# A GRU and a Runge-Kutta chain on eight cores: order of the half sums on VectorE, and a second tanh tile

## Chip, cores and metric

One Trainium2 chip, all eight of its cores. Each core works on its own 8 rows of the batch and holds all weights; the cores do not talk to each other. The metric is the device time of the slowest core in microseconds.

## The reference

Two recurrences over T = 64 time steps, for a batch of 64 and a width of 512. The first is a GRU whose state `h` starts from `cond`; its states are added to `x`. The second integrates a pair (q, p) with a Runge-Kutta step of four stages, where that new `x` is the drive.

```python
def cell(h, x):                       # GRU
    gi = x @ W_ih + b_ih
    gh = h @ W_hh + b_hh
    i_r, i_z, i_n = jnp.split(gi, 3, axis=-1)
    h_r, h_z, h_n = jnp.split(gh, 3, axis=-1)
    r = sigmoid(i_r + h_r)
    z = sigmoid(i_z + h_z)
    n = jnp.tanh(i_n + r * h_n)
    return (1.0 - z) * n + z * h
...
def _derivative(q, p, drive, coupling, bias):
    i_couple = jnp.tanh(q) @ coupling.T
    dq = q - q ** 3 / 3.0 - p + drive + i_couple + bias
    dp = EPSILON * (q + ALPHA - BETA * p)
...
# four derivatives per step, each at a q that the one before gives;
# q and p are clipped to +-20 after the step; the output is x + q of every step
```

So each time step has seven products with a 512 x 512 matrix on a moving operand of only 8 columns: four couplings (one per stage, each needing the q of the stage before) and three gates.

## The kernel before

All values lie transposed: 512 features are 4 blocks of 128 partitions, and a [128, 32] tile holds 4 blocks x 8 batch rows. Half 0 of a tile is its first 16 columns (blocks 0 and 1), half 1 the other 16. Every float32 product is made from float16 pairs: an operand is split into a high part (`hi`) and a scaled rest (`lo`), TensorE multiplies the low weights with the high operand and the high weights with both, and VectorE joins the low sum and the high sum of the PSUM bank. The first half of outputs goes to bank `ps_rk[0]`, the second to `ps_rk[1]`.

The program is written out engine by engine; each engine runs its instructions in the order of the code, and semaphores (`wait_ge`, `then_inc`) tie them together. Nothing is reordered by a scheduler. Per time step t, four stages s = 0 to 3, and in between, for the next step u = t + 1, the three gates of the GRU:

- **TensorE** runs coupling(0), gate r, coupling(1), gate n, coupling(2), gate z, coupling(3), and in 36 of the 64 steps a projection of x (`project`) behind that. A coupling is 32 products: 16 with low weights (needing only the high tanh), then 16 with high weights (needing `th_lo_ready[0]`, and from the fifth one `th_lo_ready[1]`). `rk_done[0]` comes after the eighth high product, `rk_done[1]` after the last.
- **VectorE** ends a stage with `stage_low(a)` (low sum of half a plus `rest`, gives `low`) and `stage_end(a)` (high sum plus `low`, gives `q` of the next stage, `q_raw` in stage 3), for a = 0 and 1. All these are instructions of line 493 in the profile, as are the low sums of the gates. Then come `given`, the split `tanh_lo(a)` (line 508, with a short READ_ACCUMULATOR behind it that signals `th_lo_ready[a]`), `stage_part` (`part`, needs GpSimd's square `sq`), `stage_rest` (`rest`) and the gate work. In stage 3 that is `gate_z_low`, `gate_z_sum`, then `new_h_part` (`z_part`, from `z_tanh` and `h_minus_n`) and `new_h` (`h`). `drive` (`e`) opens the next step and needs `h` and `r_drift`.
- **ScalarE** makes, for each half of q, the high tanh (`th`, signals `th_hi_ready[a]`) and the full tanh into PSUM (`ps_th`, `th_ready[a]`); in stage 3 then `n_gate`, `z_tanh`, `b_drift`, `b_kept`.
- **GpSimd** squares q (`sq`, needs `q_ready[1]`), and in stage 3 then makes `b`, `h_minus_n` and `r_drift` (needs `b_drift`).

One tanh tile `th16` serves all stages: ScalarE may overwrite its half 0 as soon as `q_ready[0]` is there, and in the order before, q half 0 stands behind `stage_low(1)`, which itself waits for the last product that reads the tile.

## Time and profile before

| what | value |
|---|---|
| time, median of 3 runs | 475.05 us (474.42 to 476.56) |
| profiled execution, span of its slowest core (core 1) | 477.3 us |
| that span less the median of the runs | 2.2 us |
| spans of the eight cores | 472.3 to 477.3 us |
| busy: TensorE matmul, VectorE | 89%, 89% of the span |
| busy: GpSimd, ScalarE | 68%, 56% |
| granted TensorE clock, mean of core 1 | 0.974 |

The profiled execution is known by its span, and its time is taken as that span. Busy shares are averages over engines that take turns, and matmul ends are modelled, so 89% does not say that TensorE or VectorE is full. What a change is worth is read from the instructions one by one in a single time step. The rows below are from the step that ends near 379 us, in the middle part of the run, at full granted clock; all times in them are microseconds from the span's start, rounded to 0.01, and a row with x2 or x16 is that many equal instructions from the first start to the last end.

### The profile page before, as it was taken

The page shows a single profiled execution, that of the slowest core. Times are in us where ns is not written, and L with a number is a line of the kernel's source. Part 1 is how long each engine was busy: PE and PEld are TensorE (multiplying, and loading weights), DVE is VectorE, ACT ScalarE, POOL GpSimd, SP SyncE. Part 2 cuts the span into 40 slices and gives each one's busy share as a digit, 9 for nine tenths or more (in the row PEclk, how much of TensorE's full clock was granted, in tenths as well). Part 3 has the DMA queues.
Part 4 walks back from the last instruction along what each step waited for, and adds up shares of the span by engine and source line. Part 5 has one row for each costly group of instructions (what it writes and reads, how often), then busy time and mean ns, then how long its engine had stood idle before and what let it go on. Part 6 is the DMA issues. An engine that isn't in the chain of part 4 may idle for free.

```text
span 477.3 us, 37607 instructions; the slowest of 8 cores (472.3 to 477.3 us)
## 1 busy us (share of the span) xinstructions
PE 424.1 (89%) x14720; PEld 403.2 (84%) x14720; DVE 423.3 (89%) x3966; ACT 268.3 (56%) x1822; POOL 324.9 (68%) x1348
## 2 busy tenths in 40 slices
PE   1649899999998899999998999999999889988985
PEld 1549899998998899998998989999898888888984
DVE  3799999999899989998988999899898999998986
ACT  4775556555555555555555555555555555555552
POOL 0217777777677777776777777677677777777774
PEclk9959999999999999999999999999999999998997
DMA  8960000000000000000000000000000000000000
GB/s 204 297 211 7 5 11 5 11 5 5 12 5 12 5 10 6 5 11 7 10 5 11 5 5 11 5 10 7 11 5 12 5 4 13 5 10 6 10 5 8
DMA packets 6802, 11.90 MB, mean 25 GB/s; under 512 B 1504, under 2 KB 3552, under 8 KB 6624
## 3 DMA queue, kind: packets, MB, share of 16 engines
q1 hardware_dynamic: 6624, 9.50, 7.0%
q8 instruction: 115, 1.88, 1.7%
q14 instruction: 63, 0.52, 0.4%
HBM read 8.45 MB, written 1.05 MB: 20 GB/s over the span
## 4 chain that ended last, share of the span: by engine, by line
PE 66%; POOL 9%; DVE 8%; issue 6%; ACT 5%; SPq 3%; DMA 3%; DVEq 0%; POOLq 0%
PE ps_rk L254 38%; PE ps_rz L254 17%; PE ps_n L254 7%; PE ps_gi L316 3%; ACT th L416 3%; DVE low L493 3%; DMA whh_raw<-whh_in 3%; POOL b_sum L779 2%; PE ps_gi L318 2%; POOL b L872 1%; POOL h_minus_n L782 1%; POOL sq L804 1%; SPq L237 1%; POOL n_sum L779 1%; SPq L229 1%
## 5 line engine op out<-in xcount | busy, mean ns | idle before, releaser
L254 PE MATMUL ps_rk<-th,cpl_lo 128*128 128x32 f16 x4096 | 145.6, 177 | 26.2 <-ACT th L416 20.4
L254 PE MATMUL ps_rk<-th,cpl_hi 128*128 128x40 f16 x4096 | 154.3, 180 | 2.5 <-issue 1.9
L254 PEld LDWEIGHTS ps_rk<-th,cpl_lo 128*128 128x128 f16 x4096 | 122.6, 96 | 37.6 <-ACT th L416 31.0
L416 ACT ACTIVATE th<-q 128x16 f16<-128x16 f32 x384 | 79.5, 207 | 100.0 <-DVE q L493 93.7
L254 PEld LDWEIGHTS ps_rk<-th,cpl_hi 128*128 128x128 f16 x4096 | 128.1, 96 | 7.2 <-issue 3.2
L493 DVE SCALAR_TENSOR_TENSOR low<-ps_rk,rest 128x16 f32<-128x16 f32 x512 | 85.8, 172 | 22.6 <-POOL h_minus_n L782 10.1
L508 DVE CUSTOM_DVE_ANT_1 th<-ps_th,th 128x16 f16<-128x16 f32 x512 | 87.0, 170 | 11.3 <-ACT ps_th L418 2.4
L254 PE MATMUL ps_rz<-h,whh_lo 128*128 128x32 f16 x2032 | 72.0, 177 | 7.7 <-DVE gi L500 4.7
L254 PE MATMUL ps_rz<-h,whh_hi 128*128 128x40 f16 x2032 | 72.7, 180 | 2.0 <-issue 1.8
L804 POOL TENSOR_TENSOR sq<-q 128x32 f32<-128x32 f32 x192 | 49.1, 256 | 36.4 <-DVE q L493 31.5
L254 PEld LDWEIGHTS ps_rz<-h,whh_lo 128*128 128x128 f16 x2032 | 61.0, 96 | 8.6 <-issue 7.0
L418 ACT ACTIVATE ps_th<-q 128x16 f32<-128x16 f32 x384 | 64.2, 167 | 0.0
L254 PEld LDWEIGHTS ps_rz<-h,whh_hi 128*128 128x128 f16 x2032 | 61.1, 96 | 2.6 <-issue 2.4
L493 DVE SCALAR_TENSOR_TENSOR q<-ps_rk,low 128x16 f32<-128x16 f32 x384 | 55.6, 169 | 0.1
L508 DVE DVE_READ_ACCUMULATOR2_ANT unused_sums<- 128x1 f32 x612 | 50.0, 82 | 0.0
L779 POOL TENSOR_TENSOR b_sum<-b_sum,b_term 128x32 f32<-128x32 f32 x126 | 33.3, 265 | 16.2 <-ACT b_term L421 11.2
L804 POOL TENSOR_TENSOR sq<-q_raw 128x32 f32<-128x32 f32 x64 | 16.8, 262 | 38.1 <-DVE q_raw L493 21.7
L497 DVE SCALAR_TENSOR_TENSOR part<-sq,q 128x32 f32<-128x32 f32 x192 | 40.9, 213 | 0.2
L416 ACT ACTIVATE th<-q_raw 128x16 f16<-128x16 f32 x128 | 26.5, 207 | 21.1 <-DVE q_raw L493 21.1
L254 PE MATMUL ps_n<-h,whh_lo 128*128 128x32 f16 x1024 | 36.6, 177 | 1.7 <-DVE unused_sums L508 1.7
L407 ACT ACTIVATE r_tanh<-r_sum 128x32 f32<-128x32 f32 x64 | 14.7, 229 | 40.3 <-DVE r_sum L500 40.3
L254 PE MATMUL ps_n<-h,whh_hi 128*128 128x40 f16 x1024 | 36.9, 179 | 0.0
(93 smaller groups left out, 977.1 us busy)
## 6 DMA issues: line engine op xcount, KB each, us to landing
wih_raw<-wih_in SPq DMA_DIRECT2D x8, 384.0 KB, 9.1
whh_raw<-whh_in SPq DMA_DIRECT2D x8, 384.0 KB, 10.8
x<-x_in SPq DMA_DIRECT2D x4, 256.0 KB, 11.8
cpl_raw<-cpl_in SPq DMA_DIRECT2D x4, 256.0 KB, 12.3
out<-x SPq DMA_DIRECT2D x16, 64.0 KB, 1.6
q<-cond_in SPq DMA_DIRECT2D x1, 16.0 KB, 9.3
q_raw<-cond_in SPq DMA_DIRECT2D x1, 16.0 KB, 8.9
h<-cond_in SPq DMA_DIRECT2D x1, 16.0 KB, 9.0
```

What stands on the lines that cost most here:

```text
L229: sp.dma_start(half_of(wih_raw, i), half_of(wih_in, i)).then_inc(wih_loaded[i], 16)
L254: return nc.tensor.matmul(ps[:, i * W16:(i + 1) * W16 - start], weights[:, k, w_cols:w_cols + P], v16[:, k, start:W16], start=first, stop= ...
L316: nc.tensor.matmul(both, wih_hi[:, k, m * P:(m + 1) * P], x16[:, k, :, steps, :].rearrange("p c t b -> p c (t b)"), start=start, stop=Fals ...
L318: return nc.tensor.matmul(at, wih_lo[:, k, m * P:(m + 1) * P], x16[:, k, 1, steps, :].rearrange("p t b -> p (t b)"), start=False, stop=k = ...
L407: nc.scalar.activation(dst[:, :], src[:, :], ACT.Tanh, scale=scale).then_inc(done, 1)
L416: nc.scalar.activation(th16[:, blocks(a), HI], by_block(stage_input(s)[:, cols(a)]), ACT.Tanh, scale=-1.0).then_inc(th_hi_ready[a], 1)
L418: nc.scalar.activation(ps_th[a][:, 0:HB], stage_input(s)[:, cols(a)], ACT.Tanh).then_inc(th_ready[a], 1)
L493: nc.vector.scalar_tensor_tensor(out=dst, in0=a, scalar=c, in1=add, op0=ALU.mult, op1=op1).then_inc(done, 1)
L497: nc.vector.scalar_tensor_tensor(out=dst, in0=a, scalar=c, in1=factor, op0=ALU.add, op1=ALU.mult).then_inc(done, 1)
L508: return nc.vector.tensor_tensor_reduce(out=dst, in0=full, in1=minus_hi, scale=-SPLIT, scalar=0.0, op0=ALU.add, op1=ALU.add, accum_out=unu ...
L779: nc.gpsimd.tensor_tensor(dst, a, b_, ALU.add).then_inc(done, 1)
L804: nc.gpsimd.tensor_tensor(sq[:, :], src, src, ALU.mult).then_inc(sq_ready, 1)
```

## The change

In every stage, `stage_end` of half 0 moves ahead of `stage_low` of half 1. Since q half 0 can now be there while TensorE still reads the tanh of this stage, the tanh tile is held twice, even and odd stages apart. In stage 3 the split of tanh half 1 moves ahead of `gate_z_low`, and `stage_rest` ahead of `gate_z_sum`. The wait for `h_minus_n`, which stood at the first low sum of stage 3, moves to `z_part`. The diff, cut (the calls of `coupling_blocks` all get `s` as their first argument):

```diff
-        th16 = sb("th16", [P, K, W16], F16)
+        th16 = [sb("th16_even", [P, K, W16], F16), sb("th16_odd", [P, K, W16], F16)]
...
-            def coupling_blocks(w, ks, out_half, first=False, last=False):
+            def coupling_blocks(s, w, ks, out_half, first=False, last=False):
...
-                        mm = products(ps_rk[out_half], i, w, m * P, th16, k, first and i == 0 and k == ks[0],
+                        mm = products(ps_rk[out_half], i, w, m * P, th16[s % 2], k, first and i == 0 and k == ks[0],
...
-                nc.scalar.activation(th16[:, blocks(a), HI], by_block(stage_input(s)[:, cols(a)]), ACT.Tanh,
+                nc.scalar.activation(th16[s % 2][:, blocks(a), HI], by_block(stage_input(s)[:, cols(a)]), ACT.Tanh,
...
             def new_h_part(u):
 
                 dve.wait_ge(z_ready, u + 1)
+                dve.wait_ge(h_minus_n_ready, u + 1)
                 add_times(z_part[:, :], z_tanh[:, :], 1.0, h_minus_n[:, :], z_part_ready)
...
-                split_lo(th16[:, blocks(a), LO], by_block(ps_th[a][:, 0:HB]), th16[:, blocks(a), HI]).then_inc(th_lo_ready[a], 1)
+                split_lo(th16[s % 2][:, blocks(a), LO], by_block(ps_th[a][:, 0:HB]), th16[s % 2][:, blocks(a), HI]).then_inc(th_lo_ready[a], 1)
...
                 if a == 0:
                     dve.wait_ge(rest_ready, i + 1)
-                    if s == 3 and t + 1 < T:
-                        dve.wait_ge(h_minus_n_ready, t + 2)
...
                 stage_low(t, s, 0)
                 if filler:
                     filler()
+                stage_end(t, s, 0)
                 stage_low(t, s, 1)
-                stage_end(t, s, 0)
                 if filler2:
                     filler2()
                 stage_end(t, s, 1)
...
-            nc.vector.memset(th16[:, :, ZERO], 0.0)
+            nc.vector.memset(th16[0][:, :, ZERO], 0.0)
+            nc.vector.memset(th16[1][:, :, ZERO], 0.0)
...
-            dve.wait_ge(h_minus_n_ready, 1)
             new_h_part(0)
             new_h(0)
...
                 tanh_lo(t, 3, 0)
                 stage_part(t, 3)
+                tanh_lo(t, 3, 1)
                 if u < T:
                     gate_z_low(u)
-                tanh_lo(t, 3, 1)
+                stage_rest(t, 3)
                 if u < T:
                     gate_z_sum(u)
-                stage_rest(t, 3)
                 stage_low(t, 3, 0)
                 if u < T:
                     new_h_part(u)
+                stage_end(t, 3, 0)
                 stage_low(t, 3, 1)
-                stage_end(t, 3, 0)
                 if u < T:
                     new_h(u)
                 stage_end(t, 3, 1)
```

How this stands in the instruction order of VectorE. At the end of stage 0 of a middle step, before (`low` and `q` twice each are the halves 0 and 1):

```order
L493 SCALAR_TENSOR_TENSOR low<-ps_rk,rest 128x16 [waits rest_ready,rk_done0]
L493 SCALAR_TENSOR_TENSOR low<-ps_rk,rest 128x16 [waits rk_done1]
L493 SCALAR_TENSOR_TENSOR q<-ps_rk,low 128x16 [waits low_ready0]
L493 SCALAR_TENSOR_TENSOR q<-ps_rk,low 128x16 [waits low_ready1]
L638 SCALAR_TENSOR_TENSOR given<-y,given_base 128x32 [waits base1_ready]
```

and now:

```order
L493 SCALAR_TENSOR_TENSOR low<-ps_rk,rest 128x16 [waits rest_ready,rk_done0]
L493 SCALAR_TENSOR_TENSOR q<-ps_rk,low 128x16 [waits low_ready0]
L493 SCALAR_TENSOR_TENSOR low<-ps_rk,rest 128x16 [waits rk_done1]
L493 SCALAR_TENSOR_TENSOR q<-ps_rk,low 128x16 [waits low_ready1]
L637 SCALAR_TENSOR_TENSOR given<-y,given_base 128x32 [waits base1_ready]
```

Each q now follows the low sum of its own half directly; the wait named in the brackets is for that low sum. Stages 1 and 2 end in the same way (in stage 2 with n_reset behind the first low sum).

From `part` of stage 3 to the last half of `q_raw`, before (`th` with `ps_th` is the split; ISA of one column is its READ_ACCUMULATOR):

```order
L497 SCALAR_TENSOR_TENSOR part<-sq,q 128x32 [waits sq_ready]
L493 SCALAR_TENSOR_TENSOR z_low<-ps_rz,gi 128x32 [waits z_done]
L508 ISA th,unused_sums<-ps_th,th 128x2x8 [waits th_ready1]
L508 ISA unused_sums 128x1
L500 TENSOR_TENSOR z_sum<-ps_rz,z_low 128x32 [waits z_low_ready]
L493 SCALAR_TENSOR_TENSOR rest<-part,given 128x32 [waits part_ready]
L493 SCALAR_TENSOR_TENSOR low<-ps_rk,rest 128x16 [waits h_minus_n_ready,rest_ready,rk_done0]
L497 SCALAR_TENSOR_TENSOR z_part<-z_tanh,h_minus_n 128x32 [waits z_ready]
L493 SCALAR_TENSOR_TENSOR low<-ps_rk,rest 128x16 [waits rk_done1]
L493 SCALAR_TENSOR_TENSOR q_raw<-ps_rk,low 128x16 [waits low_ready0]
L493 SCALAR_TENSOR_TENSOR h<-z_part,n_gate 128x32 [waits z_part_ready]
L493 SCALAR_TENSOR_TENSOR q_raw<-ps_rk,low 128x16 [waits low_ready1]
```

and now:

```order
L497 SCALAR_TENSOR_TENSOR part<-sq,q 128x32 [waits sq_ready]
L508 ISA th_odd,unused_sums<-ps_th,th_odd 128x2x8 [waits th_ready1]
L508 ISA unused_sums 128x1
L493 SCALAR_TENSOR_TENSOR z_low<-ps_rz,gi 128x32 [waits z_done]
L493 SCALAR_TENSOR_TENSOR rest<-part,given 128x32 [waits part_ready]
L500 TENSOR_TENSOR z_sum<-ps_rz,z_low 128x32 [waits z_low_ready]
L493 SCALAR_TENSOR_TENSOR low<-ps_rk,rest 128x16 [waits rest_ready,rk_done0]
L497 SCALAR_TENSOR_TENSOR z_part<-z_tanh,h_minus_n 128x32 [waits h_minus_n_ready,z_ready]
L493 SCALAR_TENSOR_TENSOR q_raw<-ps_rk,low 128x16 [waits low_ready0]
L493 SCALAR_TENSOR_TENSOR low<-ps_rk,rest 128x16 [waits rk_done1]
L493 SCALAR_TENSOR_TENSOR h<-z_part,n_gate 128x32 [waits z_part_ready]
L493 SCALAR_TENSOR_TENSOR q_raw<-ps_rk,low 128x16 [waits low_ready1]
```

The split that waits for th_ready1 has moved ahead of z_low, rest ahead of z_sum, the wait for h_minus_n_ready from the first low sum to z_part, and the second low sum behind the first q_raw.

## Rows read from the trace of the kernel before

**Rows 1.** The page: span; chain that ended last, by engine.

```profile
span 477.3 us, 37607 instructions; the slowest of 8 cores (472.3 to 477.3 us)
...
PE 66%; POOL 9%; DVE 8%; issue 6%; ACT 5%; SPq 3%; DMA 3%; DVEq 0%; POOLq 0%
```

**Rows 2.** VectorE timeline, ends of stages 0 and 1: start, duration, instruction.

```profile
373.58 0.32 DVE L493 SCALAR_TENSOR_TENSOR low<-ps_rk,rest 128x16 f32<-128x16 f32 x2
373.82 0.29 DVE L493 SCALAR_TENSOR_TENSOR q<-ps_rk,low 128x16 f32<-128x16 f32 x2
...
374.46 0.23 DVE L497 SCALAR_TENSOR_TENSOR part<-sq,q 128x32 f32<-128x32 f32 x1
374.61 0.16 DVE L508 CUSTOM_DVE_ANT_1 th<-ps_th,th 128x16 f16<-128x16 f32 x1
374.70 0.08 DVE L508 DVE_READ_ACCUMULATOR2_ANT unused_sums<- 128x1 f32 x1
...
375.15 0.37 DVE L493 SCALAR_TENSOR_TENSOR low<-ps_rk,rest 128x16 f32<-128x16 f32 x2
375.43 0.29 DVE L493 SCALAR_TENSOR_TENSOR q<-ps_rk,low 128x16 f32<-128x16 f32 x2
```

**Rows 3.** GpSimd timeline, same step: start, duration, instruction.

```profile
374.19 0.24 POOL L804 TENSOR_TENSOR sq<-q 128x32 f32<-128x32 f32 x1
...
377.46 0.29 POOL L804 TENSOR_TENSOR sq<-q 128x32 f32<-128x32 f32 x1
...
378.23 0.28 POOL L782 TENSOR_TENSOR h_minus_n<-h,n_gate 128x32 f32<-128x32 f32 x1
378.76 0.27 POOL L779 TENSOR_TENSOR r_drift<-b_drift,half_x 128x32 f32<-128x32 f32 x1 [0.25 <-ACT b_drift L421]
```

**Rows 4.** TensorE weight loads, same step; in brackets the idle time before.

```profile
374.71 0.48 PEld L254 LDWEIGHTS ps_rk<-th,cpl_hi 128*128 128x128 f16 x16
...
377.96 0.63 PEld L254 LDWEIGHTS ps_rk<-th,cpl_hi 128*128 128x128 f16 x16
379.38 0.31 PEld L254 LDWEIGHTS ps_rk<-th,cpl_lo 128*128 128x128 f16 x9 [0.80 <-ACT th L416]
```

**Rows 5.** VectorE timeline, ends of stages 2 and 3.

```profile
372.54 0.19 DVE L493 SCALAR_TENSOR_TENSOR e<-h,r_drift 128x32 f32<-128x32 f32 x1
...
376.76 0.17 DVE L493 SCALAR_TENSOR_TENSOR low<-ps_rk,rest 128x16 f32<-128x16 f32 x1
...
377.01 0.16 DVE L493 SCALAR_TENSOR_TENSOR low<-ps_rk,rest 128x16 f32<-128x16 f32 x1
377.09 0.29 DVE L493 SCALAR_TENSOR_TENSOR q<-ps_rk,low 128x16 f32<-128x16 f32 x2
...
377.78 0.19 DVE L497 SCALAR_TENSOR_TENSOR part<-sq,q 128x32 f32<-128x32 f32 x1
377.89 0.18 DVE L493 SCALAR_TENSOR_TENSOR z_low<-ps_rz,gi 128x32 f32<-128x32 f32 x1
377.99 0.16 DVE L508 CUSTOM_DVE_ANT_1 th<-ps_th,th 128x16 f16<-128x16 f32 x1
...
378.11 0.19 DVE L500 TENSOR_TENSOR z_sum<-ps_rz,z_low 128x32 f32<-128x32 f32 x1
...
378.64 0.17 DVE L493 SCALAR_TENSOR_TENSOR low<-ps_rk,rest 128x16 f32<-128x16 f32 x1 [0.25 <-POOL h_minus_n L782]
378.74 0.18 DVE L497 SCALAR_TENSOR_TENSOR z_part<-z_tanh,h_minus_n 128x32 f32<-128x32 f32 x1
...
379.21 0.19 DVE L493 SCALAR_TENSOR_TENSOR e<-h,r_drift 128x32 f32<-128x32 f32 x1
```

**Rows 6.** Who waited for whom over the run: total us, times, longest.

```profile
DVE low L493 <- POOL h_minus_n L782: 10.1, 41, 0.2
```

**Rows 7.** ScalarE timeline, stage 3.

```profile
378.33 0.23 ACT L407 ACTIVATE z_tanh<-z_sum 128x32 f32<-128x32 f32 x1 [0.40 <-DVE z_sum L500]
378.47 0.21 ACT L421 ACTIVATE b_drift<-b 128x32 f32<-128x32 f32 x1
```

More of the change, by code:

```diff
@@ L271, in coupling @@
                 pe.wait_ge(th_hi_ready[0], i + 1)
-                coupling_blocks(lo, half0, 0, first=True)
+                coupling_blocks(s, lo, half0, 0, first=True)
                 if i > 0:
                     pe.wait_ge(q_ready[1], i)
-                coupling_blocks(lo, half0, 1, first=True)
+                coupling_blocks(s, lo, half0, 1, first=True)
                 pe.wait_ge(th_hi_ready[1], i + 1)
-                coupling_blocks(lo, half1, 0)
-                coupling_blocks(lo, half1, 1)
+                coupling_blocks(s, lo, half1, 0)
+                coupling_blocks(s, lo, half1, 1)
                 pe.wait_ge(th_lo_ready[0], i + 1)
-                coupling_blocks(hi, half0, 0)
+                coupling_blocks(s, hi, half0, 0)
                 pe.wait_ge(th_lo_ready[1], i + 1)
-                coupling_blocks(hi, half1, 0, last=True).then_inc(rk_done[0], 1)
-                coupling_blocks(hi, half0, 1)
-                coupling_blocks(hi, half1, 1, last=True).then_inc(rk_done[1], 1)
+                coupling_blocks(s, hi, half1, 0, last=True).then_inc(rk_done[0], 1)
+                coupling_blocks(s, hi, half0, 1)
+                coupling_blocks(s, hi, half1, 1, last=True).then_inc(rk_done[1], 1)
             def gate(u, gate_cols, ps, done):
```

## The prediction, made before the changed kernel ran

> **What bounds the kernel now.** I read the chain that ended last first: TensorE holds 66% of it and "issue" (time in which an engine waited for nothing the profile shows) 6% [rows 1]. The chain names the engine that ran last at each moment, though, so it hides how short the margins beside it are. A time step is 32 weight blocks, 16 low and 16 high, for each of four couplings and three gates; a gate stands behind the couplings of stages 0, 1 and 2, and none behind stage 3. A run of 16 high weight loads takes 0.48 us when nothing holds it [rows 4], so a gate (two such runs) covers some 0.8 to 0.9 us of the work of the other engines between two stages. It covers it just barely, and that is the point of the whole argument.
>
> Second view: the VectorE timeline around the stage ends, beside GpSimd's. Between stage 0 and 1 the reader should follow one thread. The second q half ends at 373.82 + 0.29 = 374.11 [rows 2]; the square starts at 374.19 and ends at 374.43 [rows 3]; `part` starts at 374.46, and behind it in VectorE's queue stands the split of tanh half 1, at 374.61, whose last piece ends at 374.78 [rows 2]. TensorE's high loads of stage 1 began at 374.71 [rows 4]; at 0.48/16 = 0.03 us each the fifth, which needs this split, is due at 374.83 at the latest. Some 0.03 to 0.05 us pass from the end of a producer to its consumer's start (square end 374.43, part 374.46), so the split frees it at 374.81 to 374.83. The margin is nothing. So **the thread is second half of q, square, part, tanh split 1, matmul, low**, and half 0 is not on it.
>
> Third view: stage 3. Its 16 high loads take 0.63 us where 0.48 is normal [rows 4]: 0.15 us of waiting for the split of half 1, because `z_low` stands ahead of it (377.89, then 377.99) [rows 5]. Then the first low sum waits 0.25 us, until `h_minus_n` ends at 378.23 + 0.28 = 378.51 [rows 3, 5]; over the run that wait came 41 times and 10.1 us [rows 6]. Then TensorE's loader stands idle 0.80 us until the tanh of q_raw is there [rows 4].
>
> **The price of a direct dependence on VectorE.** The edit in all stages sets `q` half 0 right behind its own low sum, and `q` half 1 right behind its own. Independent instructions of this size start 0.08 to 0.10 us apart: low 377.01, q half 0 377.09; low 378.64, z_part 378.74 [rows 5]. A dependent pair starts only when the first has ended, plus 0.03 to 0.04: `z_low` starts 377.89, ends 378.07, `z_sum` starts 378.11 [rows 5]. For a low sum of 0.17 that is 0.21 from start to start, not 0.09. Before, the other half's instruction filled that gap. The Trainium skill, page "VectorE: DVE Perf Modes", section "The DRAIN you can't avoid", says that the next op cannot issue until the pipe is empty and that a semaphore between chained ops costs nothing extra. By that the new order would cost no slot and would give rival A's time. This trace disagrees: overlapping starts at 0.08 to 0.10 against 0.22 where one waits for the other.
>
> **Part 1, stages 0 to 2.** Let L be the start of the first low sum. After: q half 0 at L+0.21, second low at L+0.295, q half 1 at L+0.505, ending at L+0.675.
> - Stage 0: L is 373.58, so the end moves to 374.255 from 374.11: **+0.15**. Both low sums had started by 373.73, since the pair takes 0.32 [rows 2].
> - Stage 1: L is 375.15, so 375.825; before, 375.43 + 0.29 = 375.72: **+0.10** [rows 2].
> - Stage 2: n_reset stands between and fills the first gap. q half 0 goes to the second low sum's old place, 377.01, low to 377.09, q half 1 to 377.30, ending 377.47; before, 377.09 + 0.29 = 377.38: **+0.09** [rows 5].
>
> q half 0 becomes 0.02 to 0.08 earlier. That buys nothing in stages 1 to 3, as TensorE is still in its gate. The late half 1 passes through square, part and split 1 unchanged, for GpSimd's square starts 0.08 after q's end (374.11 to 374.19) and nothing delays it otherwise. Without cover, stage 1's and stage 2's low sums come 0.15 and 0.10 later. I take the margin at stage 2 as nothing too, since the same instructions stand on the same path there and L follows L by about the same time (373.58, 375.15, 376.76) [rows 2, 5].
>
> **Part 2, stage 3 and the way to the next step.** Everything here starts from the square, which moves by Part 1's 0.09 from 377.46 to 377.55 [rows 3]; it had stood both behind q and behind GpSimd's previous add, so this shift is full. `part` moves from 377.78 to 377.87. Split 1 comes right behind it: 377.98, where it was 377.99 [rows 5]. **The reordering of stage 3 gains just what the late q takes**: the matmuls and the first low sum's data come at the old time. `z_low` is now behind the split (378.08), `z_sum` 0.22 later (378.30, was 378.11), and with it `z_tanh` moves from 378.33 to 378.52, `b_drift` from 378.47 to 378.66 [rows 5, 7], and GpSimd's `r_drift` from 378.76 to 378.95, ending 379.22 [rows 3]. Two things then wait:
> - `z_part` needs z_tanh, which ends 378.75, so it starts at 378.79 (was 378.74) [rows 5]. `h_minus_n`, 0.09 later too, ends at 378.60 and no longer decides. So moving that wait frees the low sum (from 378.64 to about 378.53) and gives nothing, as q half 0 is queued behind z_part. q_raw half 1, last in its queue, starts at 378.79 + 0.09 + 0.085 + 0.21 = 379.18; before, one slot of 0.11 ahead of `e`, at 379.10.
> - `e` comes one slot after that q_raw (379.29), and needs r_drift: it starts between 379.26 and 379.32; it was 379.21 [rows 5]. That is +0.05 to +0.11. Behind `e` on VectorE are the clip, both tanh splits, part, rest, hidden_lo and the first low sum of stage 0, which is one unbroken queue.
>
> q_raw half 0 starts at 378.79 + 0.09 = 378.88, where three slots behind the first low sum gave about 378.92: some 0.03 earlier, and so is the first matmul of the next step. TensorE then waits for half 1 instead. I take **+0.10** for this part, with 0 and 0.12 as ends: 0 if r_drift is hidden and half 0 pays back.
>
> The second tanh tile adds one memset before the first weights have come and no instruction per step. It is what permits half 0 of q ahead of the second sum. I cost it at nothing; loading from another address has no price in any row.
>
> **Sum.** 0.15 + 0.10 + 0.10 = 0.35 us per step, for 63 step-to-step passages: +22 us. In part of the steps another delay covers some of it, mostly TensorE's gaps in "issue" (6% of 477 us is 29 us, of which each hides at most the shift of its own stage) [rows 1]. I estimate 2 us so covered. +20 us on the profiled execution's span of 477.3 [rows 1] is 497; that span lies 2.2 above the median of the runs, 475.05, so the predicted time is 495.
>
> **Rivals.**
> A, faster: half 0 is what counts, and half 1 keeps its slots. TensorE's first wait of a step is for half 0's tanh, 0.80 us long [rows 4], and 0.15 us is lost at split 1 in stage 3. If dependent instructions followed each other at 0.09, the split gains 0.10 and q_raw half 0 one slot more, 0.09 at most: 0.10 to 0.19 per step, 6 to 12 us, so about 466. It decides if q half 1 ends no later than L+0.53 in stage 0. Against it: the 0.22 above, and that stage 1's thread goes through half 1. Chance 0.07. This is also what the rule of the Trainium skill named above would make of the change.
> B, no change: the late half 1 is covered in stages 0 to 2 by a margin I have misread, at least 0.15 us of it. Then stage 3's split does gain 0.10 and z_sum and r_drift lose 0.10 against it: 474 to 478. Against it: the fifth high load has 0.03 us or less. Chance 0.07.
> C, a smaller loss: Part 2 comes out at nothing and the gaps absorb more. 0.25 x 63 = 16, less 4 to 6: 485 to 487. This is within my range.
>
> **How the numbers follow.** The forecast, C included, has 0.86. Its lower end is C, 485; its upper end takes 0.15 + 0.10 + 0.12 and 0.03 for slots I have counted too short, 0.40 x 63 = 25, with nothing covered and 2 us of spread: 502. A and B lie outside, 0.14 together. This measurement tells about 0.5% (2.4 us) from no change. B splits: 0.04 within, 0.03 slower. So faster 0.07, same 0.04, slower 0.89.
>
> **What would show it.** In the new profile: the pair low, q half 0 starting 0.21 apart in stages 0 and 1, and q half 1 ending 0.67 to 0.68 after L; 16 high loads of stages 1 and 2 taking 0.60 and 0.55 instead of 0.48, waiting for the VectorE split; those of stage 3 still about 0.63; no wait of low for h_minus_n, but one of z_part for z_tanh; `e` after r_drift; a step of about 7.0 us where an undisturbed one is about 6.7 (379.21 here, less the same row a step earlier at 372.54) [rows 5]. I am wrong if q half 1 does not end later, or if TensorE has margin at its fifth high load, or if the first low sum of stage 0 is led by half 0 after all.

## The result: 2.7% slower, 488.22 us

| | median | runs |
|---|---|---|
| before | 475.27 us | 474.42 to 476.56, 4 runs |
| changed | 488.22 us | 488.06 to 488.44, 4 runs |
| ratio | 1.0268 | 95% interval 1.0248 to 1.0288 |

The forecast was 495 (485 to 502): the side holds, and so does the price of a late half in stages 0 and 1; the size was 20 us against 13 measured, because the term for stages 2 and 3 did not come. The profiled execution of the changed kernel took 488.17 us, with a span of 486.4 on its slowest core.

The page of the changed kernel, its span and the chain by engine, against [rows 1]:

```profile
span 486.4 us, 37671 instructions; the slowest of 8 cores (484.2 to 486.4 us)
...
PE 72%; DVE 12%; issue 3%; ACT 3%; SPq 3%; DMA 3%; POOL 2%; POOLq 0%; DVEq 0%
```

Now the same places as before the change. All rows are of a middle step without projection, from the span's start. First VectorE at the end of stage 0, then `part` and split 1 of stage 1, which answer to [rows 2]:

```profile
387.01 0.17 DVE L493 SCALAR_TENSOR_TENSOR low<-ps_rk,rest 128x16 f32<-128x16 f32 x1
387.22 0.17 DVE L493 SCALAR_TENSOR_TENSOR q<-ps_rk,low 128x16 f32<-128x16 f32 x1
387.31 0.16 DVE L493 SCALAR_TENSOR_TENSOR low<-ps_rk,rest 128x16 f32<-128x16 f32 x1
387.51 0.17 DVE L493 SCALAR_TENSOR_TENSOR q<-ps_rk,low 128x16 f32<-128x16 f32 x1
...
388.04 0.22 DVE L497 SCALAR_TENSOR_TENSOR part<-sq,q 128x32 f32<-128x32 f32 x1
388.18 0.16 DVE L508 CUSTOM_DVE_ANT_1 th_odd<-ps_th,th_odd 128x16 f16<-128x16 f32 x1
```

Each q starts 0.21 and 0.20 us after the low sum of its own half (387.01 to 387.22, 387.31 to 387.51). The first low sum started at L = 387.01 and the second q half ends at 387.51 + 0.17 = 387.68, L + 0.67; in [rows 2] it ended at L + 0.53. `part` and the split follow: the split starts at L + 1.17, where it had been L + 1.03.

GpSimd in the same step (square of stage 1; square, h_minus_n and r_drift of stage 3), answering to [rows 3]:

```profile
387.76 0.24 POOL L803 TENSOR_TENSOR sq<-q 128x32 f32<-128x32 f32 x1 [0.21 <-DVE q L493]
...
391.17 0.25 POOL L803 TENSOR_TENSOR sq<-q 128x32 f32<-128x32 f32 x1
...
391.90 0.25 POOL L781 TENSOR_TENSOR h_minus_n<-h,n_gate 128x32 f32<-128x32 f32 x1
392.52 0.25 POOL L778 TENSOR_TENSOR r_drift<-b_drift,half_x 128x32 f32<-128x32 f32 x1 [0.37 <-ACT b_drift L421]
```

The square of stage 1 starts 0.08 after the q that it needs, as before, but that q is later, and the square starts at L + 0.75 instead of L + 0.61. The split of half 1 needs something else as well, ScalarE's full tanh of the same q half:

```profile
387.84 0.17 ACT L418 ACTIVATE ps_th<-q 128x16 f32<-128x16 f32 x1
```

It ends at 388.01, 0.17 before the split starts (388.18). The square ends at 388.00 and `part`, which stands ahead of the split, starts at 388.04. So the road over the square is the one that holds the split, as the prediction had it.

TensorE's 16 high weight loads in stages 1, 2 and 3, and the first loads of the next step, answering to [rows 4]:

```profile
388.18 0.59 PEld L254 LDWEIGHTS ps_rk<-th_odd,cpl_hi 128*128 128x128 f16 x16
...
389.90 0.57 PEld L254 LDWEIGHTS ps_rk<-th_even,cpl_hi 128*128 128x128 f16 x16
...
391.61 0.55 PEld L254 LDWEIGHTS ps_rk<-th_odd,cpl_hi 128*128 128x128 f16 x16
392.93 0.56 PEld L254 LDWEIGHTS ps_rk<-th_even,cpl_lo 128*128 128x128 f16 x16 [0.78 <-ACT th_even L416]
```

The loads of stage 1 now take 0.59 us and those of stage 2 0.57, where 0.48 is a run without a wait; stage 3 takes 0.55, where it had 0.63. So TensorE waits among its high loads in two more stages and a bit less in the third. In stage 1 that is 0.11 of the 0.15 us; the other 0.04 is lost ahead of it, in the 16 low loads, which take 0.52 and start the high ones at L + 1.17 instead of L + 1.13. The wait ahead of the next step has hardly changed, 0.78 for 0.80, and the low loads behind it now take 0.56: part of what q_raw half 0 gains is spent waiting for half 1, as forecast.

VectorE at the ends of stages 2 and 3, answering to [rows 5]:

```profile
390.43 0.17 DVE L493 SCALAR_TENSOR_TENSOR low<-ps_rk,rest 128x16 f32<-128x16 f32 x1
390.51 0.18 DVE L497 SCALAR_TENSOR_TENSOR n_reset<-r_tanh,n_hidden 128x32 f32<-128x32 f32 x1
390.63 0.17 DVE L493 SCALAR_TENSOR_TENSOR q<-ps_rk,low 128x16 f32<-128x16 f32 x1
390.72 0.17 DVE L493 SCALAR_TENSOR_TENSOR low<-ps_rk,rest 128x16 f32<-128x16 f32 x1
390.92 0.17 DVE L493 SCALAR_TENSOR_TENSOR q<-ps_rk,low 128x16 f32<-128x16 f32 x1
...
391.45 0.19 DVE L497 SCALAR_TENSOR_TENSOR part<-sq,q 128x32 f32<-128x32 f32 x1
391.56 0.17 DVE L508 CUSTOM_DVE_ANT_1 th_odd<-ps_th,th_odd 128x16 f16<-128x16 f32 x1
...
391.87 0.19 DVE L500 TENSOR_TENSOR z_sum<-ps_rz,z_low 128x32 f32<-128x32 f32 x1
392.10 0.17 DVE L493 SCALAR_TENSOR_TENSOR low<-ps_rk,rest 128x16 f32<-128x16 f32 x1
392.36 0.19 DVE L497 SCALAR_TENSOR_TENSOR z_part<-z_tanh,h_minus_n 128x32 f32<-128x32 f32 x1
...
392.88 0.19 DVE L493 SCALAR_TENSOR_TENSOR e<-h,r_drift 128x32 f32<-128x32 f32 x1
```

and ScalarE beside it, answering to [rows 7]:

```profile
392.10 0.23 ACT L407 ACTIVATE z_tanh<-z_sum 128x32 f32<-128x32 f32 x1 [0.53 <-DVE z_sum L500]
392.23 0.21 ACT L421 ACTIVATE b_drift<-b 128x32 f32<-128x32 f32 x1
```

Here is what I had not forecast. n_reset takes 0.18 us where it had taken 0.24, so stage 2's second q half starts at 390.92, L + 0.49 (L = 390.43), not L + 0.54. The square takes 0.25, not 0.29. `part` of stage 3 starts at 391.45, L + 1.02: exactly where [rows 5] has it (377.78 - 376.76). All of stage 3 is then some 0.10 earlier than I had worked out: the split at L + 1.13 instead of the old L + 1.23, `z_sum` at L + 1.44 instead of L + 1.35, `z_tanh` at L + 1.67 instead of 1.57. The first low sum of stage 3 no longer waits for h_minus_n ([rows 6] had 41 such waits); z_part waits instead for z_tanh, which ends at 392.33, and starts at 392.36. And `e`, which closes the step, starts at L + 2.45 (392.88), exactly as before (379.21 - 376.76), where I had it 0.05 to 0.11 later.

**The intervals.** The start of a stage's first low sum is a good mark, since it is the meeting point of TensorE and VectorE. These are medians over the steps 3 to 61 of all eight cores, in us, read from the profiled execution of each kernel; "sum" is the sum of the four medians, an undisturbed step. The executions are from several chips (see below), but an interval that an edit leaves alone comes out alike on all (1 to 2 in the old order is 1.608 to 1.610):

| kernel | 0 to 1 | 1 to 2 | 2 to 3 | 3 to 0 | sum |
|---|---|---|---|---|---|
| before | 1.565 | 1.610 | 1.890 | 1.621 | 6.686 |
| changed | 1.713 | 1.704 | 1.675 | 1.816 | 6.908 |
| stage 3 alone | 1.555 | 1.608 | 1.678 | 1.816 | 6.657 |
| halves 0 to 2, stage 3 old | 1.712 | 1.706 | 1.888 | 1.622 | 6.928 |
| halves 0, stage 3 old | 1.711 | 1.608 | 1.893 | 1.622 | 6.834 |
| halves 0, stage 3 new | 1.715 | 1.609 | 1.677 | 1.816 | 6.817 |
| halves 1, stage 3 new | 1.555 | 1.703 | 1.597 | 1.805 | 6.660 |
| halves 2, stage 3 new | 1.556 | 1.608 | 1.716 | 1.816 | 6.696 |
| halves 1 and 2, stage 3 new | 1.557 | 1.707 | 1.678 | 1.816 | 6.758 |
| z_low first | 1.564 | 1.609 | 1.719 | 1.651 | 6.543 |

For the change: +0.148, +0.094, -0.215, +0.195, together +0.222 us. Times 63 that is 14.0 us, against 12.95 measured. For the other kernels of the table, too, 63 times such a difference is within 2 us of the time measured, except for the one with z_low first, where it is 4.6 us too much.

### The profile page after: what moved, and what is told of

Same layout as the page of the kernel before. It is cut to its first block, busy times and chain, and to the rows that moved or that the text cites. A ratio compares the mean times of both kernels' runs of the same rounds, so it can differ in the third digit from the quotient of the medians.

```text
span 486.4 us, 37671 instructions; the slowest of 8 cores (484.2 to 486.4 us)
## 1 busy us (share of the span) xinstructions
PE 440.4 (91%) x14720; PEld 415.9 (85%) x14720; DVE 435.8 (90%) x3967; ACT 288.1 (59%) x1822; POOL 320.4 (66%) x1348
## 4 chain that ended last, share of the span: by engine, by line
PE 72%; DVE 12%; issue 3%; ACT 3%; SPq 3%; DMA 3%; POOL 2%; POOLq 0%; DVEq 0%
PE ps_rk L254 42%; PE ps_rz L254 15%; PE ps_n L254 10%; DMA cpl_raw<-cpl_in 3%; PE ps_gi L316 3%; DVE q L493 2%; DVE low L493 2%; POOL sq L803 2%; ACT z_tanh L407 2%; PE ps_gi L318 1%; ACT th_even L416 1%; DVE part L497 1%; DVE z_part L497 1%; SPq L237 1%; SPq L229 1%
## 5 line engine op out<-in xcount | busy, mean ns | idle before, releaser
L416 ACT ACTIVATE th_odd<-q 128x16 f16<-128x16 f32 x256 | 55.3, 216 | 86.3 <-DVE q L493 86.3
L254 PE MATMUL ps_rk<-th_even,cpl_lo 128*128 128x32 f16 x2048 | 78.2, 178 | 23.2 <-ACT th_even L416 18.1
L254 PEld LDWEIGHTS ps_rk<-th_even,cpl_lo 128*128 128x128 f16 x2048 | 64.8, 96 | 35.5 <-ACT th_even L416 29.2
L254 PE MATMUL ps_rk<-th_odd,cpl_hi 128*128 128x40 f16 x2048 | 85.4, 181 | 1.2 <-issue 0.4
L254 PE MATMUL ps_rk<-th_even,cpl_hi 128*128 128x40 f16 x2048 | 78.6, 181 | 0.2
L254 PE MATMUL ps_rk<-th_odd,cpl_lo 128*128 128x32 f16 x2048 | 75.0, 177 | 1.3 <-ACT th_odd L416 1.1
L254 PEld LDWEIGHTS ps_rk<-th_odd,cpl_hi 128*128 128x128 f16 x2048 | 69.0, 96 | 6.9 <-issue 1.1
L254 PEld LDWEIGHTS ps_rk<-th_even,cpl_hi 128*128 128x128 f16 x2048 | 65.5, 96 | 2.6 <-DVE unused_sums L508 0.3
L254 PEld LDWEIGHTS ps_rk<-th_odd,cpl_lo 128*128 128x128 f16 x2048 | 64.2, 96 | 1.9 <-ACT th_odd L416 1.5
L508 DVE CUSTOM_DVE_ANT_1 th_even<-ps_th,th_even 128x16 f16<-128x16 f32 x256 | 42.9, 168 | 1.2 <-issue 0.2
```

The costliest lines, as they stand in the source:

```text
L254: return nc.tensor.matmul(ps[:, i * W16:(i + 1) * W16 - start], weights[:, k, w_cols:w_cols + P], v16[:, k, start:W16], start=first, stop= ...
L416: nc.scalar.activation(th16[s % 2][:, blocks(a), HI], by_block(stage_input(s)[:, cols(a)]), ACT.Tanh, scale=-1.0).then_inc(th_hi_ready[a], 1)
L508: return nc.vector.tensor_tensor_reduce(out=dst, in0=full, in1=minus_hi, scale=-SPLIT, scalar=0.0, op0=ALU.add, op1=ALU.add, accum_out=unu ...
```

## The experiments

Kernels that ran in one set share a chip and its runs of the kernel before. The sets did not all run on the same chip, and the kernel before took 475.0 and 475.3 in two sets, 480.3 and 479.3 in two others; so ratios are compared, not microseconds of different sets.

### 1. The parts apart

**Stage 3 alone.** The changed kernel with the halves of stages 0 to 2 put back:

```diff
-                stage_end(t, s, 0)
                 stage_low(t, s, 1)
+                stage_end(t, s, 0)
```

> Only the stage 3 part of the change: stages 0 to 2 end in the old order (both low sums, then both halves of q); stage 3 has the split of half 1 ahead of z_low, rest ahead of z_sum, the wait for h_minus_n at z_part and q_raw half 0 ahead of the second low sum. Late-half theory (the loss is made in stages 0 to 2, one direct low-to-q dependence at a time, and stage 3 comes out even because z_sum and with it r_drift move back as far as the split moves forward): the first low sum of stage 3 is free of h_minus_n, the 16 high loads of stage 3 take about 0.55 us instead of 0.63, e still waits for r_drift; the time is that of before within 2 us, 473 to 477. Rival, stage 3 reordering is what loses (about 0.10 per step as the prediction had it): 480 to 483. Rival, the stage 3 reordering gains its 0.10 us of the split in full: 467 to 470.

Measured: 474.04 us against 474.97, ratio 0.9987 (0.9970 to 1.0003). VectorE: first low sum of stage 2, first low sum and z_part of stage 3.

```profile
406.56 0.17 DVE L493 SCALAR_TENSOR_TENSOR low<-ps_rk,rest 128x16 f32<-128x16 f32 x1
...
408.24 0.17 DVE L493 SCALAR_TENSOR_TENSOR low<-ps_rk,rest 128x16 f32<-128x16 f32 x1
408.50 0.19 DVE L497 SCALAR_TENSOR_TENSOR z_part<-z_tanh,h_minus_n 128x32 f32<-128x32 f32 x1
```

The low sum of stage 3 comes 1.68 after that of stage 2 instead of 1.88, and z_part 0.26 behind it instead of 0.10. What the low sum wins, z_part waits away: interval 2 to 3 falls by 0.21, 3 to 0 grows by 0.20. The 16 high loads of stage 3 take 0.52 us, where I expected about 0.55. The late-half theory had said even, and it is even.

**Halves of stages 0 to 2 alone**, stage 3 and its wait in the old order:

```diff
-                dve.wait_ge(h_minus_n_ready, u + 1)
                 add_times(z_part[:, :], z_tanh[:, :], 1.0, h_minus_n[:, :], z_part_ready)
...
                     dve.wait_ge(rest_ready, i + 1)
+                    if s == 3 and t + 1 < T:
+                        dve.wait_ge(h_minus_n_ready, t + 2)
...
-                tanh_lo(t, 3, 1)
                 if u < T:
                     gate_z_low(u)
-                stage_rest(t, 3)
+                tanh_lo(t, 3, 1)
                 if u < T:
                     gate_z_sum(u)
+                stage_rest(t, 3)
...
-                stage_end(t, 3, 0)
                 stage_low(t, 3, 1)
+                stage_end(t, 3, 0)
```

> The other part alone: q half 0 ahead of the second low sum in stages 0, 1 and 2, tanh tile twice; stage 3 wholly in the old order with its wait for h_minus_n at the first low sum. Late-half theory: 0.147 + 0.092 us per step in stages 0 and 1 as the trace of the changed kernel shows, near nothing in stage 2, so 0.24 x 63 = 15 us on 475: 488 to 491. Rival, the stage 3 reordering loses 0.10 per step and the halves less: 481 to 484.

Measured: 489.53 us, ratio 1.0309 (1.0281 to 1.0338). The whole loss is here, and the rival (stage 3 loses 0.10 per step) falls.

**Halves of stage 0 alone**, with half 0 first in `stage_ends` only where `s == 0`:

```diff
-                stage_end(t, s, 0)
-                stage_low(t, s, 1)
+                if s == 0:
+                    stage_end(t, s, 0)
+                    stage_low(t, s, 1)
+                else:
+                    stage_low(t, s, 1)
+                    stage_end(t, s, 0)
```

> The changed kernel with stages 1 and 2 back in the old order of halves, so that of the three early stages only stage 0 has q half 0 ahead of the second low sum. Late-half theory: the first low sum of stage 1 comes 1.71 us after that of stage 0 (1.56 before), that of stage 2 again 1.61 after it; 0.147 x 63 = 9.3 us above the kernel with stage 3 alone: 483 to 485. Rival, the loss is spread over all waits and does not add up stage by stage: the time is nearer the changed kernel, 487 to 489, or nearer before, 477.

The kernel that ran differs from this text: its stage 3, with the wait, was in the old order, so it compares with before. Measured: 482.77 us, ratio 1.0168 (1.0141 to 1.0196), just under the 483 to 485 expected. The step is 0.148 longer than before, all of it between stages 0 and 1. Run again as meant, in a later set:

> The changed kernel with stages 1 and 2 in the old order of halves: q half 0 first in stage 0 only, stage 3 as changed. (The run meant for this had stage 3 in its old order.) Late-half theory: the four intervals between first low sums are 1.71, 1.61, 1.68 and 1.82 us, 0.15 per step over the kernel with stage 3 alone, and the terms add: 7 to 9 us above that kernel, a ratio of 1.014 to 1.019 to before. Rival: stage 0's delay too is met by a margin once stage 3 is new, as stage 1's was: 1.000 to 1.005.

Measured: 486.07 us against 479.3, ratio 1.0119 (1.0062 to 1.0176). The intervals are 1.715, 1.609, 1.677 and 1.816 as expected, 0.160 per step over stage 3 alone. The ratio's middle is below the 1.014 to 1.019 that I expected, its interval reaches into it and not into the rival's.

**Stage 3 with the halves in the old order**, so that low, z_part, low, q_raw, h, q_raw follow each other (the edit against the kernel with stage 3 alone):

```diff
                     new_h_part(u)
-                stage_end(t, 3, 0)
                 stage_low(t, 3, 1)
+                stage_end(t, 3, 0)
```

> The stage 3 queue of the change (split ahead of z_low, rest ahead of z_sum, wait for h_minus_n at z_part), but low, z_part, low, q_raw, h, q_raw as before, and stages 0 to 2 in the old order. Late-half theory: q_raw half 1 ends where it does with the new order because in stage 3 h fills the gap behind the second low sum; half 0 comes 0.09 us later and is not on the path, so the time is that of the kernel with stage 3 alone within 1.5 us, 473 to 477. Rival, q_raw half 0 leads the next step: 5 us (0.085 x 63) above that kernel.

Measured: 474.09 us, ratio 0.9983 (0.9967 to 0.9999): the same as stage 3 alone. In stage 3 half 0 ahead costs nothing and gains nothing. That it costs nothing fits the order of the queue, in which `h` fills the gap behind the second low sum.

### 2. Stages 1 and 2 apart, and together

The edit is that of "Halves of stage 0 alone" with another condition, which is `s == 1`, then `s == 2`, then `s in (1, 2)`; stage 3 as changed:

```diff
-                stage_end(t, s, 0)
-                stage_low(t, s, 1)
+                if s == 1:
...
```

> The changed kernel with q half 0 ahead of the second low sum in stages 1 and 3 only, stages 0 and 2 in the old order. Late-half theory: +0.097 us per step over the kernel with stage 3 alone (474.0), 6 us, so 479 to 481. If instead the term of stage 1 is what the three early stages together gave beyond stage 0 (5.4 us for stages 1 and 2), the number is 479.5 and stage 2 has nothing left.

Measured: 475.44 us against 475.27, ratio 1.0002 (0.9991 to 1.0013). The expectation missed: stage 1's 0.095 is there (1.703), but the next interval gives back 0.081 (1.597 for 1.678). VectorE: first low sum and n_reset of stage 2, part of stage 3; then GpSimd's square.

```profile
374.19 0.17 DVE L493 SCALAR_TENSOR_TENSOR low<-ps_rk,rest 128x16 f32<-128x16 f32 x1
374.28 0.18 DVE L497 SCALAR_TENSOR_TENSOR n_reset<-r_tanh,n_hidden 128x32 f32<-128x32 f32 x1
...
375.13 0.19 DVE L497 SCALAR_TENSOR_TENSOR part<-sq,q 128x32 f32<-128x32 f32 x1
```

```profile
374.84 0.25 POOL L807 TENSOR_TENSOR sq<-q 128x32 f32<-128x32 f32 x1
```

Counted from L = 374.19, the square starts at L + 0.65 and takes 0.25, and part stands at L + 0.94, where before has L + 0.70, 0.29 and L + 1.02. n_reset takes 0.18.

> The same with stages 2 and 3 only. Two theories of why stage 2 added nothing at the part of stage 3 in the changed kernel: (a) GpSimd's two b sums came later against n_reset there (because stages 0 and 1 had moved everything else), n_reset took 0.18 instead of 0.24 us and the square 0.25 instead of 0.29, which gave back what the late half cost; then, with stages 0 and 1 in the old order, the overlap is as before, n_reset takes 0.24 again, part of stage 3 comes 0.09 later against the first low sum of stage 2, and the time is 478.5 to 480; (b) stage 2 has a margin of its own, whatever the others do: then 474 to 475.5.

Measured: 476.83 us, ratio 1.0035 (1.0021 to 1.0049), between the two theories. The same rows:

```profile
407.88 0.17 DVE L493 SCALAR_TENSOR_TENSOR low<-ps_rk,rest 128x16 f32<-128x16 f32 x1
407.97 0.24 DVE L497 SCALAR_TENSOR_TENSOR n_reset<-r_tanh,n_hidden 128x32 f32<-128x32 f32 x1
...
408.94 0.19 DVE L497 SCALAR_TENSOR_TENSOR part<-sq,q 128x32 f32<-128x32 f32 x1
```

```profile
408.66 0.25 POOL L807 TENSOR_TENSOR sq<-q 128x32 f32<-128x32 f32 x1
```

n_reset takes 0.24 again, as (a) said, and the square starts at L + 0.78, the full 0.08 later. But the square still takes 0.25: b_raw (408.62) starts 0.04 ahead of it here and no longer together with it. So (a) had two savings where only one comes with it, and 0.04 of the 0.08 reach part (L + 1.06). Then both together:

> q half 0 first in stages 1, 2 and 3, stage 0 in the old order. Stage 1 alone cost 0.3% and stage 2 alone 0.5% against the kernel with stage 3 alone. Queue theory: before the square of stage 3 stand VectorE's late half and GpSimd's own queue (b_sum, b_sum, q_sum, n_sum), which starts from the q of stage 2 and not from its low sums; each of the two changes moves only one of the two paths far, the two together move both, so their costs do more than add: intervals 1.555, 1.70, 1.68, 1.82, 0.09 to 0.10 us per step, 5 to 6 us, ratio to before 1.008 to 1.012. Rival, plain sum of the two: 0.04 per step plus nothing, ratio 1.004 to 1.006.

Measured: 482.62 us against 479.3, ratio 1.0056 (1.0030 to 1.0081). The step is as the queue theory said: 1.557, 1.707, 1.678, 1.816, which is 0.101 over stage 3 alone, while the two single changes give 0.003 and 0.039. The time is lower than I expected from it (1.008 to 1.012): it lies where the plain sum has it (1.004 to 1.006). So only the intervals speak for the queue theory, and the times of the runs alone would be explained by two costs that add.

What the intervals and rows say: the square of stage 3 has two ways to be late, VectorE's second q half of stage 2, and the sums on GpSimd, which begin from the q that stage 2 starts from and not from its low sums. Delay only the low sums (stage 1 alone) and GpSimd's sums run clear of n_reset, which becomes shorter, so that half of the delay is won back there, and the rest at the square. Delay only the q half (stage 2 alone) and the square is won back. With both, the two savings are spent once and stage 2's own 0.09 is just covered by them.

### 3. Is the square's length really b_raw's doing?

One instruction of the kernel before moved:

```diff
-                if u < T:
-                    end_b(t)
                 tanh_lo(t, 3, 0)
+                if u < T:
+                    end_b(t)
```

> The kernel before with one VectorE instruction moved: b_raw of stage 3 behind the first tanh split, so that it no longer starts with GpSimd's square. A test of the theory that the square took 0.29 us and not 0.25 because b_raw read the on-chip memory beside it: then the square takes 0.25 here and part of stage 3 starts 0.04 earlier against the first low sum of stage 2 (0.99 instead of 1.03). Rival, the length of the square comes from elsewhere: it stays 0.29. b, h_minus_n and r_drift start later, by up to 0.15 us per step, so that the time may well rise, up to 484.

Measured: 486.25 us against 480.29, ratio 1.0122 (1.0060 to 1.0184), from two runs; the interval 2 to 3 grew from 1.890 to 2.008 us, the kind of loss expected from the later b. VectorE's b_raw and GpSimd's square:

```profile
379.89 0.19 DVE L493 SCALAR_TENSOR_TENSOR b_raw<-q,b_sum 128x32 f32<-128x32 f32 x1
```

```profile
379.64 0.24 POOL L804 TENSOR_TENSOR sq<-q 128x32 f32<-128x32 f32 x1
```

The square takes 0.24 when b_raw starts 0.25 later. Its length is shown to be the other engine's doing. The kernel before shows the same by itself, over the steps 3 to 61 of all eight cores: in the 370 steps in which b_raw started within 0.01 us of the square, the square took 0.29 in the median; in 61 steps b_raw had started some 0.04 earlier, still overlapping it, and it took 0.25; in 24 steps b_raw came over 0.3 later, and it took 0.24. So not the overlap as such is dear, but starting at the same moment. The second half of the expectation missed: part did not come earlier (L + 1.06), since b_raw now stands directly ahead of it in the queue. For n_reset no instruction was moved, and the evidence is the distance in time: over 64 steps its median is 237 ns before and 181 ns after, where b_sum starts 0.06 ahead of n_reset in the first and 0.18 ahead in the second. Within the kernel before, again over all eight cores, n_reset took 0.24 in the 391 steps with 0.05 to 0.07 between them and 0.18 in the 58 with 0.14 or more. Of before and of after, min, median and max in ns:

```profile
L497 DVE SCALAR_TENSOR_TENSOR n_reset<-r_tanh,n_hidden x64: 181/237/259, 32.7 to 465.3; 128x32 f32<-128x32 f32 x64
```

```profile
L497 DVE SCALAR_TENSOR_TENSOR n_reset<-r_tanh,n_hidden x64: 174/181/267, 33.7 to 474.4; 128x32 f32<-128x32 f32 x64
```

The Trainium skill, page "SBUF — State Buffer", section "Who interferes with whom", says that a VectorE instruction with two inputs in SBUF contends with a GpSimd instruction that reads SBUF, and calls the shared ports an exclusive lock. The pairs here are of that kind, and the trace agrees that one of the two becomes longer, by 0.04 to 0.06 us. It does not show that one waits until the other has ended: the square and b_raw start within 0.01 us of each other and end 0.29 and 0.19 later, not 0.25 + 0.19.

### 4. A version that beats both

Since z_sum, z_tanh and z_part set the end of stage 3, z_low can use the hole in which VectorE waits for the tanh of half 1. From the kernel before, one tanh tile, all halves in the old order, the wait for h_minus_n at z_part:

```diff
                 tanh_lo(t, 3, 0)
-                stage_part(t, 3)
                 if u < T:
                     gate_z_low(u)
                 tanh_lo(t, 3, 1)
+                stage_part(t, 3)
                 if u < T:
                     gate_z_sum(u)
                 stage_rest(t, 3)
```

> The kernel before (old order of halves in all stages, one tanh tile), with the wait for h_minus_n at z_part, and in stage 3 the order split 0, z_low, split 1, part, z_sum, rest: z_low in the hole in which VectorE waits for the tanh of half 1, part behind the split. Theory that the first gap of stage 3 is now set by z_sum, z_tanh, z_part and by r_drift: z_sum comes 0.13 us earlier than in the kernel with stage 3 alone, and all behind it, 0.13 x 63 = 8 us: 465 to 468. Rival, another chain (h_minus_n, or the last matmuls of coupling 3) takes over at once: 472 to 474.

Measured: **470.89 us against 475.27, ratio 0.9905 (0.9883 to 0.9928)**. It beats both kernels; the gain is 4.4 us and not 7 to 10, between the theory's 465 to 468 and the rival's 472 to 474. VectorE, from the first low sum of stage 2 (then z_low, split 1, part, z_sum, rest, low and z_part of stage 3):

```profile
363.84 0.17 DVE L493 SCALAR_TENSOR_TENSOR low<-ps_rk,rest 128x16 f32<-128x16 f32 x1
...
364.84 0.19 DVE L493 SCALAR_TENSOR_TENSOR z_low<-ps_rz,gi 128x32 f32<-128x32 f32 x1
364.95 0.17 DVE L508 CUSTOM_DVE_ANT_1 th<-ps_th,th 128x16 f16<-128x16 f32 x1
...
365.04 0.19 DVE L497 SCALAR_TENSOR_TENSOR part<-sq,q 128x32 f32<-128x32 f32 x1
365.14 0.18 DVE L500 TENSOR_TENSOR z_sum<-ps_rz,z_low 128x32 f32<-128x32 f32 x1
365.26 0.19 DVE L493 SCALAR_TENSOR_TENSOR rest<-part,given 128x32 f32<-128x32 f32 x1
365.56 0.17 DVE L493 SCALAR_TENSOR_TENSOR low<-ps_rk,rest 128x16 f32<-128x16 f32 x1
365.67 0.19 DVE L497 SCALAR_TENSOR_TENSOR z_part<-z_tanh,h_minus_n 128x32 f32<-128x32 f32 x1
```

z_low has gone ahead of the split, z_sum starts at L + 1.30 (L + 1.35 before, L + 1.44 with the changed stage 3), and z_part at L + 1.83 instead of L + 1.98. `rest`, now last, ends at 365.45 and the low sum follows at 365.56: a step is 0.143 shorter than before in the median, 9.0 us over 63. Half of that arrives. The medians are of undisturbed steps; the mean of this kernel's steps is 0.160 above the sum of its medians, against 0.138 for before, so the means differ by 0.121, 7.6 us. The profiled execution of before was itself some 4 us slower than its median run (see "Span and median" below), which leaves some 4 us, as measured. By this reckoning this kernel's steps are disturbed more than those of a median run of before; by what is open.

> The same with b_drift ahead of z_tanh on ScalarE, so that r_drift on GpSimd no longer stands behind z_tanh. If e waits for r_drift in the kernel with z_low first, this gives 0.02 to 0.04 us per step, 1 to 2.5 us less; if e waits for q_raw's queue, nothing. Rival: b comes too late and z_tanh waits for it, 1 to 3 us more.

Measured: 471.02 us, ratio 0.9906 (0.9891 to 0.9921): nothing, so e does not wait for r_drift there. In the kernel with z_low first r_drift had ended at 366.04 and h at 366.12, and e started at 366.16. The edit on ScalarE:

```diff
+                    act.wait_ge(b_ready, u + 1)
+                    times(b_drift[:, :], b[:, :], -HALF / BETA, b_drift_ready)
                     gate_tanh(u, z_tanh, z_sum, z_sum_ready, z_ready, 0.5)
-                    old_b(u)
+                    times(b_kept[:, :], b[:, :], B_KEPT, b_kept_ready)
```

One step more of the same on the kernel with z_low first, z_sum ahead of part too:

```diff
                 tanh_lo(t, 3, 1)
-                stage_part(t, 3)
                 if u < T:
                     gate_z_sum(u)
+                stage_part(t, 3)
                 stage_rest(t, 3)
```

> The kernel with z_low first, and now z_sum ahead of part as well: split 0, z_low, split 1, z_sum, part, rest. z_sum starts 0.09 us earlier against the first low sum of stage 2 (1.21 instead of 1.30), z_tanh and r_drift with it; z_part is then held by h_minus_n, whose end at 1.73 stays, so it gains 0.02 to 0.06. Theory: undisturbed steps 0.02 to 0.06 us shorter, 1 to 4 us less, 467 to 470, less whatever TensorE's gaps without a cause in the profile take back. Rival: rest, now last, holds the first low sum of stage 3: no gain or up to 2 us more.

Measured: 482.26 us against 480.29, ratio 1.0030 (1.0007 to 1.0053). The rival has the cause and too small a price: against the 0.9905 of the kernel with z_low first this is 1.3%, some 6 us, where it said up to 2. Here part and rest follow each other with no instruction between:

```profile
373.41 0.19 DVE L500 TENSOR_TENSOR z_sum<-ps_rz,z_low 128x32 f32<-128x32 f32 x1
373.52 0.18 DVE L497 SCALAR_TENSOR_TENSOR part<-sq,q 128x32 f32<-128x32 f32 x1
373.74 0.22 DVE L493 SCALAR_TENSOR_TENSOR rest<-part,given 128x32 f32<-128x32 f32 x1
374.06 0.17 DVE L493 SCALAR_TENSOR_TENSOR low<-ps_rk,rest 128x16 f32<-128x16 f32 x1
```

z_sum at 373.41, part at 373.52; rest must wait for part's end and starts 0.22 behind it, and the first low sum waits for rest and starts at 374.06 (interval 2 to 3 is 1.875, where the kernel with z_low first has 1.719). There, rest also starts 0.22 behind part (365.04 to 365.26), but z_sum stands in between and costs no time of its own; here z_sum stands ahead, pushes part back, and the gap is empty. It is the same price as in the change itself: a direct dependence on VectorE, with nothing in between.

## Why the prediction was right in its side and too large

- **Bound by the thread through half 1.** Right. Stage 0's late half moved the next low sum by 0.146 to 0.160 us with nothing absorbed, in four kernels (1.711 to 1.715 for 1.555 to 1.565).
- **Price of a direct dependence, 0.21 instead of 0.09.** Right: 0.21 and 0.20 in the rows above. Stage 0: 0.15 forecast, 0.148 measured. Stage 1: 0.10 forecast, 0.094 measured. The Trainium skill, page "VectorE: DVE Perf Modes", section "The DRAIN you can't avoid", says of a chain of copies that a semaphore behind each costs nothing extra; instructions of this size do not bear that out, 0.21 against 0.09. The same section says that a next instruction that is not held starts earlier, with which the starts 0.08 to 0.10 apart agree; the prediction left this sentence out, so rival A followed from half of the section only.
- **Stage 2, +0.09 at the square, "this shift is full".** This step failed. The second q half moved by 0.04 from the low sum and part not at all (L + 1.02 in both), and the 16 high loads of stage 3 fell to 0.55 where I had left them at 0.63. I had taken the durations of n_reset (0.24) and of the square (0.29) as theirs; they were those of instructions that met one on the other engine, and the change moved the meetings. That the two savings just cover stage 2's cost is chance, not design: in stage 2 alone only one of them comes, and part is 0.04 later.
- **Part 2, +0.10 per step.** Failed through the step above: the sum of intervals 2 to 3 and 3 to 0 changed by -0.02, as -0.215 + 0.195. This one term is 0.12 x 63 = 7.6 us too large, against a miss of 7.0. Inside it, the claims on order held: the split's gain went to waiting, the first low sum was freed of h_minus_n and gained nothing, z_part took over the wait for z_tanh. But the split did gain its 0.10 against [rows 5], where I had it gain 0.01, and z_sum lost 0.09 instead of 0.19. `e` lost nothing. That it stands "after r_drift" is not shown: r_drift ended 0.11 us before it and h 0.06.
- **2 us covered by gaps.** 14.0 from the medians against 12.95 measured is 1.1. In the two profiled executions "issue" fell from 6% to 3% of the chain, and the weight loads' gaps named "issue" for ps_rk fell, before first, then changed:

```profile
PEld ps_rk L254 <- issue: 6.4, 18, 0.6
```

```profile
PEld ps_rk L254 <- issue: 1.3, 5, 0.5
```

  Such gaps were also small in two more kernels with late halves in stage 0 (0.4 and 0.8 us) and in the one with stage 2 alone (1.1), but not in the one with stage 0 alone that ran later on another chip (3.2); what makes them, and whether the step's length or the chip decides, is open.
- **Span and median.** I set the span 2.2 us above the median. In the changed kernel a run's time is about 1.8 above its span, so the profiled execution of before (span 477.3) was some 4 us slower than its median run. As the sum is a difference, this did not move the forecast, but 14.0 and 12.95 should not be compared closer than that.
- **Rival A** fell with its condition: q half 1 ends at L + 0.67. **Rival B** fell in stage 0; in stage 1 alone something like it is true, for another reason than a margin at the fifth load. **Rival C** came nearest, 485 to 487 for 488.2: its Part 2 at nothing is what happened, its larger cover by gaps (4 to 6 us) is not.

## What to carry to other kernels

With instructions this small, the order on an in-order engine decides by what stands between a producer and its consumer: interleave two independent chains, and put nothing behind its own producer that could have another instruction in between. Before moving a half of something forward, find which half the slowest thread runs through; here it was the other one. And a freed wait counts only up to the next wait in the same queue: see what the instruction right behind is waiting for.

## What the runs showed of the hardware that I had not expected

- The length of a small instruction depends on what the other engine starts beside it, and on the distance between the starts: GpSimd's square took 0.29 us when b_raw started within 0.01 of it, 0.25 when b_raw had started 0.04 ahead, and 0.24 away from it; VectorE's n_reset took 0.24 us when b_sum started 0.06 ahead and 0.18 us when it started 0.18 ahead. Such differences of 0.04 to 0.06 are a third to two thirds of what one late half cost (0.15 and 0.09).
- Delays of two stages on the same thread added to 0.10 us per step in the intervals, where the single ones gave 0.003 and 0.039; the times of the runs do not confirm it.
- The kernel before took 475.0 to 475.3 us in two sets of runs and 479.3 and 480.3 in two others on other chips, 1% apart; only ratios within a set can carry an effect of 0.5%. What makes the difference, and whether every kernel has it to the same degree, no run here shows.
